# One warm-up matmul more, three mask operations and two pieces of token work moved, in an alignment and feed-forward kernel

**Profile.** One profiled execution on the slowest core, in us unless ns is written; L12 is line 12 of the kernel. 1 busy time (PEld: TensorE's weight loads), 2 busy tenths in 40 slices (PEclk: granted clock), 3 DMA queues, 4 the chain that ended last, 5 costly groups with the idle time before them and its releaser, 6 DMA issues.

```text
span 182.2 us, 3483 instructions
## 1 busy us (share of the span) xinstructions
PE 110.1 (60%) x1109; PEld 76.7 (42%) x1109; DVE 154.0 (85%) x737; ACT 105.2 (58%) x195; POOL 40.4 (22%) x101
## 2 busy tenths in 40 slices
PE   6999970000267500000004878999999999989990
PEld 6799960000146200000001334655666666656670
DVE  4999968999999999999999179998898989894441
ACT  3777685899992000053150079878777786877710
POOL 7955894000000000000000000014051322223150
PEclk9999997555555885555555899999999999999999
DMA  4995018300079600010203421005463729193666
GB/s 158 351 351 186 5 14 351 127 0 0 2 244 338 230 0 0 0 60 14 72 14 116 70 37 24 4 0 61 58 62 53 77 45 104 18 112 34 81 66 168
DMA packets 19602, 16.88 MB, mean 93 GB/s; under 512 B 5760, under 2 KB 19200, under 8 KB 19456
## 3 DMA queue, kind: packets, MB, share of 16 engines
q1 hardware_dynamic: 14336, 12.69, 21.5%
q0 software_dynamic: 3808, 3.67, 17.1%
q10 hardware_dynamic: 1440, 0.30, 0.8%
HBM read 7.48 MB, written 9.18 MB: 91 GB/s over the span
## 4 chain that ended last, share of the span: by engine, by line
DVE 43%; PE 30%; DMA 8%; POOL 6%; ACT 3%; issue 3%; SPq 2%; ACTq 1%; DVEq 0%; POOLq 0%
PE y L1330 12%; PE h L1311 8%; DMA X<-in_x_dram 6%; DVE Y L1089 6%; DVE R L873 6%; PE t L1311 4%; DVE A L841 3%; DVE enter L1076 3%; DVE carry L861 3%; DVE bcarry L1075 3%; DVE M L862 3%; PE e L1270 3%; POOL lengths L461 3%; SPq L317 2%; DVE Y L1086 2%
## 5 line engine op out<-in xcount | busy, mean ns | idle before, releaser
L482 POOL DMA_DIRECT2D out_dram<-E x14 | 17.0, 1217 | 129.8 <-DVE E L1060 129.8
L1330 PE MATMUL y<-w2T,XT 128*128 128x256 bf16 x256 | 37.7, 273 | 0.4 <-DVE XT L1050 0.4
L1330 PEld LDWEIGHTS y<-w2T,XT 128*128 128x128 bf16 x256 | 24.9, 98 | 14.7 <-DVE XT L1050 0.7
L1348 PE MATMUL h<-w1T 128*128 128x512 bf16 x21 | 6.5, 463 | 36.5 <-DVE XT L969 36.5
L653 ACT ACTIVATE h_int<-h,b_s 128x512 int16<-128x512 f32 x37 | 25.3, 686 | 4.9 <-PE h L1311 4.3
L1311 PE MATMUL h<-M,w1T 128*128 128x512 bf16 x74 | 21.9, 380 | 0.5 <-ACT M L646 0.4
L659 ACT ACTIVATE code<-Y,shifts 128x640 bf16<-128x640 bf16 x3 | 2.5, 829 | 31.5 <-DVE enter L1076 31.5
L1050 DVE TENSOR_SCALAR XT<-h_int 128x1024 bf16<-128x1024 int16 x28 | 12.1, 439 | 8.6 <-ACT h_int L653 8.6
L1254 PE MATMUL t<-ident_bf,w_raw 128*128 128x128 bf16 x32 | 4.6, 312 | 24.3 <-ACT w_raw L587 22.7
L1348 PEld LDWEIGHTS h<-w1T 128*128 128x128 bf16 x21 | 2.2, 116 | 40.4 <-DVE XT L969 37.3
L653 ACT ACTIVATE h_int<-t,b_s 128x512 int16<-128x512 f32 x19 | 13.0, 686 | 3.3 <-PE t L1311 3.0
(11 more groups left out here) (231 smaller groups left out, 291.2 us busy)
## 6 DMA issues: line engine op xcount, KB each, us to landing
X<-in_x_dram SPq DMA_DIRECT2D x8, 512.0 KB, 9.1
out_dram<-b_s SPq DMA_DIRECT2D x7, 512.0 KB, 5.6
out_dram<-E POOLq DMA_DIRECT2D x14, 256.0 KB, 4.3
w_raw<-in_L_ffn_w_dram SPq DMA_DIRECT2D x2, 1024.0 KB, 5.9
S<-in_ctx_dram SPq DMA_DIRECT2D x1, 512.0 KB, 4.0
out_dram<-E SPq DMA_DIRECT2D x4, 128.0 KB, 3.0
path_dram<-A SPq DMA_DIRECT2D x3, 160.0 KB, 1.8
path_dram<-XT SPq DMA_DIRECT2D x3, 160.0 KB, 1.9
```

Source lines behind the costliest of these rows:

```text
L482: nc.gpsimd.dma_start(tiles_out[:, b:b + 2, quad_of(g), :], res[:, g % 2, 2 * h:2 * h + 2, :], accum_op=ALU.add).then_inc(out_stored[g % 2 ...
L1330: mm = nc.tensor.matmul(bank67[t // 2][:, t % 2, :], hq[:, g % 2, n, t * P:t * P + P], w2T[:, n, :], start=(n == 0 and not bias), stop=(n ...
```

**Timings so far.**

- median of 3 runs: 183.89 us (183.82 to 183.96)
- the profiled execution: 183.96 us, its span 182.2 us
- VectorE busy: 154.0 us (85%)
- TensorE matmul busy: 110.1 us (60%)
- ScalarE busy: 105.2 us (58%)
- GpSimd busy: 40.4 us (22%)
- chain that ended last: DVE 43%, PE 30%, DMA 8%, POOL 6%, ACT 3%

**Computes.**

```python
def _align_one(small, large):              # 64 context rows, 512 tokens, 256 wide
    D = _pairwise_euclidean(small, large)  # sqrt(|a|^2 + |b|^2 - 2ab)
    R = _dtw_cost(D)                       # R[i,j] = D[i,j] + min(up, left, diagonal)
    i_idx, j_idx, valid = _backtrack(R, T_small, T_large)
    contrib = small[i_idx] * valid[:, None]
    return jnp.zeros((T_large, d)).at[j_idx].add(contrib)

def _L0_ffn_ref(x, w1, b1, w2, b2):
    h = quantized_linear(x, w1, b1)        # 8-bit fixed point inputs and weights
    h = quantized_relu(h)
    return quantized_linear(h, w2, b2)

x = x + vmap(_align_one)(ctx, layernorm(x))          # x: (8, 512, 256), ctx: (8, 64, 256)
x = x + _L0_ffn_ref(layernorm(x), w1, b1, w2, b2)    # hidden width 1024
```

**Patch.**

`keep_warm` runs 15 matmuls where it ran 14 before the first alignment. GpSimd makes the lengths of part 1 ahead of the sums of part 3. The three operations of `order_masks` run on VectorE ahead of the first product's transpose, where they ran behind the last distances. For group 2 ScalarE copies the second half of the turned tokens after it has rounded the last hidden block (`n == 7`) of group 1; it copied both halves ahead of that block (`n == 6`).

```diff
--- before.py
+++ after.py
@@ -42,7 +42,7 @@
 NH = HID // P
 OT = D // P
 ACT_ONE, W_ONE = 16.0, 64.0
-WARM = (14, 5, 2)
+WARM = (15, 5, 2)
 
 QMAX, QMIN = 127.0, -128.0
 
@@ -469,8 +469,8 @@
             for k in range(LOADS - 1):
                 spread_of(k)
             token_lengths(0)
+            token_lengths(1)
             spread_of(LOADS - 1)
-            token_lengths(1)
             token_lengths(2)
             token_lengths(LOADS - 1)
 
@@ -696,11 +696,8 @@
                     if g + 2 < NG:
                         if n == (2 if g else 1):
                             deviation(g + 2)
-                        if g and n in (5, 6):
-                            copy_xqT(g + 2, n - 5)
-                        if g == 0 and n == 6:
-                            for k in range(KH):
-                                copy_xqT(g + 2, k)
+                        if n in ((5, 6) if g else (6, 7)):
+                            copy_xqT(g + 2, n - (5 if g else 6))
 
         @block.vector
         def _(v):
@@ -891,6 +888,7 @@
             load_moments(2)
             scales(0)
             load_moments(3)
+            order_masks()
             turned(0)
             scales(1)
             distances(0)
@@ -902,7 +900,6 @@
             distances(2)
             last_distances(0)
             last_distances(1)
-            order_masks()
             v.wait_ge(rooted, 2 * LOADS + 2)
             to_chunks(0, SLOTS // 4)
             v.wait_ge(skewed, 2)
```

**Estimate beforehand.** It took GpSimd to set the early part's end and TensorE to be full from group 2's first hidden block to 163 us. Its terms, 0.6 + 0.6 - 0.1 = +1.1 us, gave 185.0 us, range 184.1 to 185.7 us.

**Effect.** Change in run time: +1.1%.

The kernel after takes 185.39 us, the median of four runs (184.9 to 186.42), against 183.85 us. The ratio is 1.0112, 95% interval 1.0084 to 1.0141: about 2.1 us of 183.85 us, between 1.5 and 2.6 us, which would make 185.9 us. It rests on more executions than the four, 38 of the kernel after (184.9 to 186.71 us), and leaves out one slow execution of 403.56 us. The kernel after is slower. The profiled executions give 183.96 us before and 185.91 us after, with spans of 182.2 and 184.0 us.

The account below looks back on a forecast made before the run.

Parts of the forecast that it names:

- The idle time of GpSimd: Early part: GpSimd waits for the reciprocal of part 1 from 20.10 to about 21.2 us, some 1.1 us.
- part of this idle time comes back: Early part: small GpSimd operations overlap VectorE's products differently (0.65 us beside them, 0.2 us alone), leaving +0.6 us.
- The forecast's way to a faster kernel: Early part: eight or so GpSimd operations at 0.2 us, lengths ending 1.5 us earlier, 183.0 us; chance of faster 0.12.
- The masks' old place: Behind the last distances: taking the masks away gives at most 0.1 us, as the next transpose also waited for ScalarE's root.
- The split copy: First hidden block of group 2, at 124.23 us: starts 0.6 us later, and the delay reaches the end, +0.6 us.
- The extra warm-up matmul: Before the first alignment: its 0.22 us fits into TensorE's 0.88 us of idle time, so it costs nothing.

**Why the prediction was right in direction and too small.**

The main cause: the change makes GpSimd, whose operations set the end of the early part, wait 1.3 to 1.6 us for a reciprocal. The mask operations stand ahead of that reciprocal on VectorE (it starts at 20.17 us before, 21.32 us after), and the new order of GpSimd, the lengths of part 1 ahead of the sums of part 3, needs it at about 20.2 us, with no other work left in front. With these two moves alone the kernel took 184.93 us against 183.25 us (ratio 1.0081); with the same two moves and the reciprocal made ahead of the masks it took 183.94 us against 183.79 us (ratio 1.0005). The rest is the split copy, the second half of the turned tokens copied only after one more rounding: alone 184.04 us against 183.25 us (ratio 1.0027). Their ratios add to 1.0108, and the whole change has 1.0112. That makes 185.9 us, above the 185.7 us at which the forecast range ended.

- The idle time of GpSimd was forecast from 20.10 us to about 21.2 us, 1.1 us. Measured 1.32 us after the change and 1.64 us with the two moves alone. This step held, a little small. It gave the masks the 0.82 us of their old place; in the new one, beside GpSimd's first lengths, they took 1.03 us after the change and 20.35 - 19.14 = 1.21 us with the two moves alone, where the subtraction of 0.22 us took 0.62 us.
- The step that failed is the next one: that part of this idle time comes back since GpSimd would collide less with VectorE, so that 0.6 us was counted. No row showed which collision would go away. Nothing came back. From the end of the first lengths to the start of the last, GpSimd took 28.24 - 20.10 = 8.14 us before, without a wait.

```profile
28.24 1.37 POOL L461 TENSOR_TENSOR lengths<-aa,bb 128x256 f32<-128x256 f32 x2
```

After, it took 29.75 - 20.28 = 9.47 us, 1.32 us of it idle, which leaves 8.15 us of work. With the two moves alone it was 9.78 us, 1.64 us of it idle, again 8.14 us. The collisions only changed places. Before, six small operations of this stretch took 0.62 to 0.67 us; after, four took 0.62 to 0.73 us and one 0.52 us, and one pair of lengths took 1.64 us instead of 1.19 us. That they do so because VectorE's products slide back with GpSimd's operations, each waiting for the other, is argued and not shown. The term was worth 1.5 us instead of 0.6 us, and that is most of the distance between the 185.0 us given and the 185.9 us that the ratio makes of the time before.
- The forecast's way to a faster kernel, that GpSimd's slowed operations run at 0.2 us instead of 0.65 us, counted eight or so of them. There were six, so it was worth at most 6 x 0.45 = 2.7 us, less the idle time. None of it came.
- The masks' old place was valued at 0.1 us at most. From the last addition to the transpose behind it there were 32.87 - 31.32 = 1.55 us before and 34.31 - 32.83 = 1.48 us after: 0.07 us. The move bought almost nothing because VectorE now idles 0.73 us there, until ScalarE's root is done.

```profile
32.87 0.91 DVE L830 STREAM_TRANSPOSE Dm<-E 128x320 f32<-128x320 f32 x2
```

```profile
34.31 0.91 DVE L827 STREAM_TRANSPOSE Dm<-E 128x320 f32<-128x320 f32 x2 [0.73 <-ACT E L504]
```

- The split copy was forecast at 0.6 us, through to the end. With the copy split alone, TensorE idled 1.02 us ahead of the block instead of 0.44 us, and the kernel lost 0.5 us (0.2 to 0.8). From the first alignment matmul to VectorE's last sum it took 74.71 us instead of 74.11 us. The step held, and so in the main did its reason, that TensorE was full until 163 us, so that nothing could take the delay in. Up to 158 us it idled 0.03 us at most in any stretch of 4 to 8.5 us; between 158 and 164.5 us it had 0.5 us of idle time, but that took nothing in either.
- The extra warm-up matmul was forecast to cost nothing. Without it the otherwise changed kernel took 186.09 us against 183.79 us (ratio 1.0121), no better than with it (1.0112). The step held as far as the times can tell, but its room was misjudged. The 0.88 us of idle time before the first alignment came from one execution, whose granted clock rose early (at about 101.4 us); after the change it rose at about 104.2 us and the trace shows no idle time there. The alignment still did not come later: it started 5.81 us after the path's store, and 5.84 us in the kernel without the extra matmul.
- Why one operation of GpSimd takes 0.65 us and another like it 0.20 us: the long ones overlap a VectorE operation with two inputs from SBUF. Before, a 0.65 us operation of GpSimd started at 20.51 us beside the product that ran from 20.41 to 21.10 us.

```profile
20.41 0.69 DVE L788 TENSOR_TENSOR h_int<-h_int,rstd 128x512 f32<-128x512 f32 x1
20.51 0.65 POOL L435 TENSOR_SCALAR gap_scaled<-mean_gap 128x8 f32<-128x8 f32 x1
```

The Trainium skill, page "SBUF — State Buffer", section "Who interferes with whom", says that a VectorE instruction with two SBUF inputs contends with a GpSimd instruction that reads SBUF, and that the loser blocks. This case's trace agrees, with 0.65 us against 0.20 us, as far as spans on GpSimd can be trusted.

**What to carry to other kernels.**

Moving small work into an earlier place on a busy engine is priced by who waits for the operations behind it: masks of 0.8 us (1.0 to 1.2 us in their new place) ahead of one reciprocal cost 1.3 to 1.6 us of another engine that was setting the end, and the same masks behind that reciprocal cost nothing that could be measured. Two moves can cost more together than apart, when one takes away the work that hid the other's delay: GpSimd waited 0.35 us and 0.15 us with each alone, 1.64 us with both. Try the pair. When a stall is put into a chain of two engines that wait for each other, count all of it, and no saving from a different overlap, unless a row shows which collision goes away.

**What the runs showed of the hardware that was not expected.**

GpSimd's work from the end of its first lengths to the start of its last, with the wait for the reciprocal taken off, stayed within 0.2 us in all eight traces: 8.08 us with the reciprocal first, 8.27 us with the masks alone moved, and 8.14 or 8.15 us in the other six, although the single operations beside VectorE's changed between 0.20 and 0.65 us from kernel to kernel.

The granted clock of TensorE did not rise at the same point of the warm-up. The share granted in each microsecond shows 0.82 in 101 to 102 us before, which is a rise from the 1.2 GHz level to the 2.4 GHz level near 101.4 us, in a warm-up that began at 98.35 us. After the change it shows:

```profile
103.00:104.00 1.00, 1.00 (x3) 0.30 (x2) 0.00 (x0) 0.00 (x0) 0.00 (x0) 0.50 0.44 65
104.00:105.00 1.00, 1.00 (x6) 0.45 (x4) 0.00 (x0) 0.00 (x0) 0.00 (x0) 0.89 0.48 71
```

That is stretch, its length, the busy time of PE, PEld, DVE, ACT and POOL, the granted clock, the DMA share and GB/s. The rise falls near 104.2 us, in a warm-up whose first recorded matmul is at 100.17 us, and the warm-up ends only as the first alignment starts. TensorE had idled for 36 us ahead of it in both. The experiments' traces with 14 warm-up matmuls differ alike: TensorE idled 0.56 to 0.66 us ahead of the first alignment in four of them and not at all in two, with GpSimd's order alone changed and with the reciprocal first. In those two the granted clock was 0.50 until 103 us, in warm-ups recorded from 98.5 us on. So the slack that a warm-up has ahead of real work differs between executions of nearly the same code, and one trace is not enough to size it.
